# A local attention stage written out in one order per engine

**Profile.** How to read it: one execution, slowest core, us unless ns; L and a number is a source line. 1 busy time by engine, 2 the same in 40 slices (tenths; PEclk the granted TensorE clock), 3 DMA queues, 4 the chain that set the end, 5 groups by cost and what they waited for, 6 DMA issues and landing times.

```text
span 218.5 us, 4392 instructions; the slowest of 8 cores (216.6 to 218.5 us)
## 1 busy us (share of the span) xinstructions
PE 185.9 (85%) x1726; PEld 125.6 (57%) x1726; DVE 147.8 (68%) x368; ACT 83.9 (38%) x169; POOL 84.1 (38%) x110
## 2 busy tenths in 40 slices
PE   4878878688999778988698487999999998799992
PEld 2477655455755565646477123454445667688892
DVE  7789744739677757667427748888888756463263
ACT  3034672333603622236221576567776510010000
POOL 8966235799310110000011028677779760100002
PEclk9999988999999979999769967999999999999999
DMA  6999991000000000000000000000000000000000
GB/s 125 246 222 322 354 316 64 0 3 4 3 0 0 0 4 0 3 0 3 0 0 3 0 0 3 0 1 3 0 1 0 3 0 0 3 0 0 0 3 24
DMA packets 2036, 9.37 MB, mean 43 GB/s; under 512 B 224, under 2 KB 864, under 8 KB 1760
## 3 DMA queue, kind: packets, MB, share of 16 engines
q1 hardware_dynamic: 2016, 9.09, 14.5%
HBM read 8.96 MB, written 0.13 MB: 42 GB/s over the span
## 4 chain that ended last, share of the span: by engine, by line
PE 63%; DVE 21%; ACT 6%; issue 4%; DMA 2%; POOL 1%; SPq 1%; POOLq 0%; DVEq 0%; ACTq 0%
PE PS L813 7%; PE PS L925 6%; PE PS L803 4%; PE PS L488 4%; PE PS L804 4%; PE PS L575 2%; PE PS L940 2%; DVE NMP L1412 2%; DMA R<-in_rows 2%; PE PS L462 2%; PE PS L829 2%; PE PS L785 2%; PE PS L492 2%; PE PS L405 2%; PE PS L432 2%
## 5 line engine op out<-in xcount | busy, mean ns | idle before, releaser
L1195 POOL TENSOR_TENSOR SM<-SM,powm 128x1 f32<-128x1 f32 (+2 forms) x12 | 7.3, 609 | 55.7 <-DVE SM L1352 55.7
L1794 DVE TENSOR_REDUCE NMW<-PS 128x1 f16<-128x512 f32 x32 | 20.7, 686 | 7.6 <-PE PS L785 7.1
L968 ACT ACTIVATE AREA<-PS,LN_LIFT 128x512 f32<-128x512 f32 (+1 forms) x24 | 14.8, 632 | 22.2 <-PE PS L466 14.7
L1319 POOL TENSOR_TENSOR VP<-VP,AREA 128x512 f32<-128x512 f32 x16 | 20.3, 1269 | 7.3 <-ACT AREA L1136 6.5
L1136 ACT ACTIVATE AREA<-PS,LN_LIFT 128x512 f32<-128x512 f32 x32 | 20.3, 684 | 7.0 <-PE PS L804 4.0
L416 PE MATMUL PS<-identb 128*128 128x128 bf16 x246 | 20.2, 248 | 2.7 <-POOL identb L1180 2.1
L416 PEld LDWEIGHTS PS<-identb 128*128 128x128 bf16 x246 | 18.6, 114 | 4.1 <-POOL identb L1180 2.1
L1412 DVE TENSOR_REDUCE NMP<-PS 128x4 f16<-128x512 f32 (+2 forms) x24 | 14.1, 623 | 4.3 <-PE PS L433 4.2
L1194 POOL TENSOR_TENSOR SM<-SM,powm 128x1 f32<-128x1 f32 x2 | 1.1, 550 | 41.3 <-DVE SM L1352 41.3
L1800 DVE RECIPROCAL V<-PS 128x256 f32<-128x256 f32 x8 | 14.0, 1756 | 2.9 <-PE PS L822 2.6
L813 PE MATMUL PS<-AREA,VX 128*64 128x256 f32 x128 | 15.6, 386 | 0.0
(11 more groups left out here) (306 smaller groups left out, 413.7 us busy)
## 6 DMA issues: line engine op xcount, KB each, us to landing
W<-in_w SPq DMA_DIRECT2D x1, 3460.0 KB, 29.1
W<-in_w SPq DMA_DIRECT2D x1, 1888.0 KB, 19.1
AREA<-in_convrows SPq DMA_DIRECT2D x1, 768.0 KB, 12.9
AREA<-in_w SPq DMA_DIRECT2D x1, 512.0 KB, 7.9
R<-in_rows SPq DMA_DIRECT2D x1, 512.0 KB, 10.0
W<-in_w SPq DMA_DIRECT2D x1, 416.0 KB, 13.4
W<-in_w SPq DMA_DIRECT2D x1, 259.0 KB, 7.0
W<-in_w SPq DMA_DIRECT2D x1, 256.0 KB, 3.9
```

Source lines behind the costliest of these rows:

```text
L968: f(PN[:, n % RING, 0:HG * nq], bank(4 + n % 2, 0, HG * nq), func, scale=scale, bias=bias).then_inc(*did("p"))
L1319: g_.tensor_tensor(XS[:, c % 2], XS[:, c % 2], PX[:, c % 2, kt], ALU.add).then_inc(*did("xadd" if kt == NK - 1 else None))
L1794: v.tensor_reduce(NMW[:, c, m:m + 1], bank(1 + n % 2 if n else 3), AX.X, ALU.max, negate=True).then_inc(*did("xmax"))
```

**Old kernel.**

| | us |
|---|---|
| time, median of 2 runs | 220.74 (220.28 to 221.2) |
| profiled execution, own time | 220.27 |
| its span on the slowest core (core 7) | 218.5 |
| spans of the 8 cores | 216.6 to 218.5 |
| TensorE busy in the span | 185.9 (85%) |
| VectorE busy | 147.8 (68%) |
| ScalarE busy | 83.9 (38%) |
| GpSimd busy | 84.1 (38%) |

**Computes.**

```python
def local_window_attn(Q, K, V):               # window W = 32
    sc = einsum('bhnid,bhnjd->bhnij', Qb, Kw) / sqrt(D)   # Kw: this block of keys and the one before
    p = softmax(where(mask, sc, -inf), axis=-1)
    return einsum('bhnij,bhnjd->bhnid', p, Vw)

lat = x.reshape(B, N_LATENTS, chunk, C).mean(axis=2)      # 64 latents
q, k, v    = x @ wq, x @ wk, x @ wv
gq, gk, gv = x @ wgq, lat @ wgk, lat @ wgv
local  = local_window_attn(q, k, v)                       # 16 heads
remote = softmax(gq @ gk.T / sqrt(8) + mask) @ gv @ r_out_w
# each gated by a sigmoid of x's values with gate_local_w, gate_remote_w
y = (gate_local * local + gate_remote * remote) @ w_out
# then x + y, layer norm, and a cross attention of 16 heads of width 64
```

**Patch.** The loop is taken away for this attention alone, and each engine's stream is written out. Both tiles' queries and keys are projected ahead of the first maxima; the latent projections come ahead of the first scores, in bank 7; both key stacks go to bank 6, with a wait for its reader; each tile's values and gates have a bank of their own. VectorE's copy of the cross attention's values moves to ScalarE. The eleven warming products ahead of the values are gone. `weigh` calls stand in runs, and the latent steps of the two tiles apart from each other. In the diff below, unchanged arguments of the mapping are shortened.

```diff
-    ('ffn', 1): 18, ('ffn', 2): 24, ('window', 0): 8, ('window', 4): 11, ('to_wide', 0): 8, ...
+    ('ffn', 1): 18, ('ffn', 2): 24, ('window', 0): 8, ('to_wide', 0): 8, ...
-PE_20, PE_21 = (0, 1, 1, 2, 3, 4, 5, 5), (1, 3, 4, 4, 6, 12)
-ACT_20, ACT_21 = (0, 1, 1, 2, 5), (0, 1, 4, 12)
-DVE_20, DVE_21 = (0, 2, 2, 2, 3, 4, 5, 5), (0, 4, 4, 4, 8, 12)
-POOL_21 = (8,)
 # TensorE
             def shift_rows(L, t, g):
-                elif L == 2 and t == 0:
-                    pe.wait_ge(sig["v2"], 1)
-                    pe.wait_ge(sig["gate"], 1)
                 elif L == 2:
-                    pe.wait_ge(sig["gqT"], 1)
+                    pe.wait_ge(sig["v2"], t + 1)
+                    pe.wait_ge(sig["gate"], t + 1)
             def weigh(L, t, i):
-                    if (L, t) == (2, 1):
-                        pe.wait_ge(sig["remT"], 1)
+                    if L == 2:
+                        pe.wait_ge(*((sig["ks2"], 2) if t == 0 else (sig["remT"], 1)))
-            def stacks2(t):
+            def query_stack2(t):
                 pe.wait_ge(sig["qc"], 2 + t + 1)
-                pe.wait_ge(sig["xkv"], 1)
                 stack(t, QUERIES, t).then_inc(sig["q_ps"], 1)
-                if t:
-                    pe.wait_ge(sig["xkl"], 1)
-                stack(6 + t, KEYS_, t).then_inc(sig["k_ps"], 1)
+
+            def key_stack2(t):
+                pe.wait_ge(sig["qc"], 2 + t + 1)
+                pe.wait_ge(*((sig["ks2"], 1) if t else (sig["xkv"], 1)))
+                stack(6, KEYS_, t).then_inc(sig["k_ps"], 1)
             def values2(t):
                 pe.wait_ge(sig["wg"], 1)
-                if t == 0:
-                    pe.wait_ge(sig["q"], 3)
-                else:
-                    pe.wait_ge(sig["qs"], groups_before(2, 0) + NG)
-                mm(bank(0, 0, P), XT[:, tile(t)], weight("v2"), start=True, stop=True)
+                pe.wait_ge(sig["q"], 2 + t + 1)
+                mm(bank(t, 0, P), XT[:, tile(t)], weight("v2"), start=True, stop=True)
...
             def latent_stacks():
                 pe.wait_ge(sig["xp"], 1)
-                pe.wait_ge(sig["q"], 4)
-                mm(PS[0:64, 1, 0:S], weight("gq"), XT[:], start=True, stop=True)
+                pe.wait_ge(sig["xkl"], 1)
+                mm(PS[0:64, 7, 0:S], weight("gq"), XT[:], start=True, stop=True)
...
             def latent_scores(t):
-                if t == 0:
-                    pe.wait_ge(sig["k4_2"], 2)
-                else:
-                    pe.wait_ge(sig["v2"], 2)
-                    pe.wait_ge(sig["gate"], 2)
+                if t:
+                    pe.wait_ge(sig["qs"], groups_before(2, 0) + NG)
-            for n, step in enumerate([x_transpose(0), queries_keys2(0), x_transpose(1),
-                                      stacks2(0), values2(0)] + lead(2, 0)):
-                keep_warm(("window", n))
-                step()
-            attention(2, 0, [queries_keys2(1), stacks2(1), latent_stacks, values2(1), maxima(2, 1, 0),
-                             latent_scores(0), ahead(2, 1, 0), latent_scores(1)], PE_20)
-            attention(2, 1, [both(latent_transpose), both(latent_weigh), both(latent_back), latent_out]
-                            + to_wide(0)[1:], PE_21)
+            keep_warm(("window", 0))
+            x_transpose(0); queries_keys2(0); x_transpose(1); key_stack2(0)
+            latent_stacks(); query_stack2(0); queries_keys2(1); values2(0)
+            maxima_scores(2, 0, 0); maxima_scores(2, 0, 1); query_stack2(1); key_stack2(1)
+            shift_rows(2, 0, 0); maxima_scores(2, 0, 2); latent_scores(0); scores(2, 0, 0)
+            maxima_scores(2, 0, 3); shift_rows(2, 0, 1); values2(1); shift_rows(2, 0, 2)
+            weigh(2, 0, 0); shift_rows(2, 0, 3); scores(2, 0, 1); scores(2, 0, 2)
+            maxima_scores(2, 1, 0); maxima_scores(2, 1, 1); scores(2, 0, 3)
+            latent_scores(1); latent_transpose(0); shift_rows(2, 1, 0)
+            maxima_scores(2, 1, 2); maxima_scores(2, 1, 3); scores(2, 1, 0); scores(2, 1, 1)
+            latent_weigh(0); maxima_scores(2, 1, 4); shift_rows(2, 1, 1); maxima_scores(2, 1, 5)
+            latent_transpose(1); scores(2, 1, 2); maxima_scores(2, 1, 6); scores(2, 1, 3)
+            latent_back(0); latent_weigh(1); maxima_scores(2, 1, 7); shift_rows(2, 1, 2)
+            weigh(2, 0, 1); weigh(2, 0, 2); shift_rows(2, 1, 3); latent_back(1)
+            scores(2, 1, 4); scores(2, 1, 5); latent_out(); weigh(2, 0, 3)
+            weigh(2, 1, 0); weigh(2, 1, 1); weigh(2, 1, 2); weigh(2, 1, 3)
+            out_project(2, 0); scores(2, 1, 6); scores(2, 1, 7)
+            weigh(2, 1, 4); weigh(2, 1, 5); weigh(2, 1, 6); weigh(2, 1, 7)
+            transpose_tile(XN, 0, "xnT_ps", "xn", 1)
 # ScalarE
+            act.wait_ge(sig["single_ps"], SINGLE_PS["xv"])
+            f(VX[:], bank(6, 0, NK * XD).rearrange("p (k d) -> p k d", k=NK), ACT.Copy).then_inc(*did("xkv"))
             copy_xT(5, 0); high_parts2(0); copy_xT(6, 1); copy_queries(0, 3, 0)
-            gates2(0)
-            attention(2, 0, [high_parts2(1), copy_queries(1, 4, 1), latent_queries, gates2(1), latent_exp(0)], ACT_20)
-            attention(2, 1, [latent_exp(1), both latent_copy, both latent_back, normed(0)], ACT_21)
+            high_parts2(1); latent_queries(); gates2(0); copy_queries(1, 4, 1)
+            weights(2, 0, 0); weights(2, 0, 1); gates2(1); weights(2, 0, 2); latent_exp(0)
+            weights(2, 0, 3); latent_copy(0); latent_exp(1); weights(2, 1, 0); weights(2, 1, 1)
+            latent_copy(1); weights(2, 1, 2); latent_back(0); weights(2, 1, 3); latent_back(1)
+            weights(2, 1, 4); weights(2, 1, 5); weights(2, 1, 6); weights(2, 1, 7); normed(0)
 # VectorE
-            for t in range(NT):
-                norm_apply(X, Y, (t,), norms[3, t], "x3")
-            wide_values()
-            low_parts2(0); wide_keys(); keys2(0); values2(0); lead(2, 0)
-            attention(2, 0, [sums_and_low_parts, keys2(1), latent_stacks, values2(1), maxima(2, 1, 0),
-                             latent_less_max(0), ahead(2, 1, 0), latent_less_max(1)], DVE_20)
-            attention(2, 1, [gates, third_out(0), remote, nothing] + to_wide(0)[1:], DVE_21)
+            norm_apply(X, Y, (0,), norms[3, 0], "x3"); wide_keys(); chunk_sums(0)
+            norm_apply(X, Y, (1,), norms[3, 1], "x3"); low_parts2(0); chunk_sums(1)
+            keys2(0); head_stacks(2, 0, KS); latent_stacks(); low_parts2(1); values2(0)
+            max_unit(2, 0, 0); max_unit(2, 0, 1); keys2(1); shift(2, 0, 0); max_unit(2, 0, 2)
+            latent_max(0); shift(2, 0, 1); max_unit(2, 0, 3); shift(2, 0, 2)
+            head_stacks(2, 1, KS); shift(2, 0, 3); values2(1); latent_less(0); gates()
+            max_unit(2, 1, 0); max_unit(2, 1, 1); latent_max(1); shift(2, 1, 0); latent_less(1)
+            max_unit(2, 1, 2); max_unit(2, 1, 3); latent_norm(0); shift(2, 1, 1)
+            max_unit(2, 1, 4); max_unit(2, 1, 5); max_unit(2, 1, 6); latent_norm(1)
+            max_unit(2, 1, 7); shift(2, 1, 2); shift(2, 1, 3)
+            remote(); third_out(0); residual(2, 0); second_norm(0)
```

More of the change, by code:

```diff
@@ L91 @@
     'start': 10, ('qkv', 1): 1, ('stacks', 0): 28, ('stacks', 1): 1, (0, 0, 0): 49, (0, 0, 1): 8, (0, 0, 5): 8,
-    ('ffn', 1): 18, ('ffn', 2): 24, ('window', 0): 8, ('window', 4): 11, ('to_wide', 0): 8, ('to_wide', 1): 4, ('to_wide', 2): 34,
+    ('ffn', 1): 18, ('ffn', 2): 24, ('window', 0): 8, ('to_wide', 0): 8, ('to_wide', 1): 4, ('to_wide', 2): 34,
     'norm': 34,
@@ L678, in queries_keys2 @@
                 mm(bank(t, 2 * P, P), weight("k2"), XT[:, tile(t)], start=True, stop=True).then_inc(sig["qc_ps"], 1)
-            def stacks2(t):
+            def query_stack2(t):
                 pe.wait_ge(sig["qc"], 2 + t + 1)
-                pe.wait_ge(sig["xkv"], 1)
                 stack(t, QUERIES, t).then_inc(sig["q_ps"], 1)
-                if t:
-                    pe.wait_ge(sig["xkl"], 1)
-                stack(6 + t, KEYS_, t).then_inc(sig["k_ps"], 1)
+            def key_stack2(t):
+                pe.wait_ge(sig["qc"], 2 + t + 1)
+                pe.wait_ge(*((sig["ks2"], 1) if t else (sig["xkv"], 1)))
+                stack(6, KEYS_, t).then_inc(sig["k_ps"], 1)
             def values2(t):
                 pe.wait_ge(sig["wg"], 1)
-                if t == 0:
-                    pe.wait_ge(sig["q"], 3)
-                else:
-                    pe.wait_ge(sig["qs"], groups_before(2, 0) + NG)
-                mm(bank(0, 0, P), XT[:, tile(t)], weight("v2"), start=True, stop=True)
+                pe.wait_ge(sig["q"], 2 + t + 1)
+                mm(bank(t, 0, P), XT[:, tile(t)], weight("v2"), start=True, stop=True)
                 for a in range(2):
-                    ins = mm(bank(0, P + a * P, P), WGT[:, a, :], XT[:, tile(t)], start=True, stop=True)
+                    ins = mm(bank(t, P + a * P, P), WGT[:, a, :], XT[:, tile(t)], start=True, stop=True)
                 ins.then_inc(sig["v2_ps"], 1)
```

(180 more changed lines are left out.)

8 lines of the change are left out of this document (removed).

**Estimate beforehand.** TensorE was taken to bound the stage, though not by its work alone; savings of 4 (end), 1 (start) and 1.5 us (middle) sum to 6.5, so 220.7 us becomes 214.2, between 209.0 and 219.0.

**Outcome.** The kernel now needs 3.9% less time.

The changed kernel takes 212.75 us, the median of 11 runs (211.91 to 213.99), against 221.4 us before, the median of 10 runs (220.28 to 222.86): ratio 0.9606, 95% interval 0.957 to 0.9642, so 8.7 us less. The profiled execution has a span of 212.0 us on core 1, the slowest, and 207.1 to 212.0 us over the eight cores. TensorE is busy 183.1 us (86%), VectorE 147.0, ScalarE 84.0, GpSimd 84.1: 8.7 us have gone, and hardly any work with them.

The account below looks back on a forecast made before the run.

Parts of the forecast that it names:

- The end is poor, 4 us go.: Stage's end, 104 to 112 us: TensorE busy 5.88 of 8 us; spread latent steps and late value products save 4 us.
- The start gives 1 us.: Stage's start: warming products (1.17 us) go, projections take their place, VectorE's chain to the first maximum stays; 1 us saved.
- The middle is nearly full and can give little: 1.5 us of gaps.: Stage's middle, from 92 us: TensorE busy 7.24 of 8 us; earlier stacks and latents close perhaps 1.5 us of gaps.
- The rival: Stage's start: lower clock some 10 us longer costs about 6 us; 221 or 225 us (within 2% 0.26, slower 0.07).
- The clock from 104 to 112 us: Stage's end: granted clocks of 0.82 and 0.50; the needed work there estimated at about 4 us at full clock.

**Why the prediction was right in its direction and short in its sum.**

The kernel went from 221.4 to 212.75 us (ratio 0.9606, interval 0.957 to 0.9642). **The main cause is the new order of the streams, TensorE's above all**: what VectorE and ScalarE wait for now comes first, and what nobody waits for yet fills the waits at the stage's end. It shows in three parts, none of which is the whole. Built up from the kernel before, by ratios times 221.4 us: the new start alone 2.1 us (0.9905); the latent steps of the two tiles apart and ahead of tile 0's output on top 3.3 us (0.9755 together); and the rest, chiefly the value products held back behind the products for the maxima, 3.3 us (0.9606). The intervals of the two kernels in between are 0.004 and 0.006 to either side, about 1 us, so the split is rough, but taking either of two parts away from the changed kernel alone gives the same picture: 216.67 us with the latents in a row, 216.66 us with the value products one by one, each about 3 us slower by the ratios.

Point by point:

- **"The end is poor, 4 us go."** Right in mechanism, a little small. From the last maximum to tile 0's norm the stage took 11.71 us and takes 6.91: 4.8 us. The latents did wait in a row. What the prediction did not see in its rows is why the 1.76 us wait was there: VectorE normed the latents behind tile 0's reciprocal, gate and product. With those two steps swapped and nothing else, the kernel before got 2.1 us faster and its end 3.5 us shorter on a core at full clock.
- **"The start gives 1 us."** Wrong in place. The start, up to the first maximum, got 0.4 us longer (6.26 to 6.69): TensorE makes the second tile's and the latents' projections there. The warming products were priced at 1.17 us from the slowest core, the only one of eight whose start lay below full clock; putting them back into the changed kernel made its start 0.15 us longer. The gain from the new start comes later; alone it shortened the middle by 2.6 us, and the kernel by 2.1 us.
- **"The middle is nearly full and can give little: 1.5 us of gaps."** This is the step that failed. From the first maximum to the last the stage went from 19.45 to 15.21 us, 4.2 us. Two errors lie in it. The gaps were larger than read: TensorE was busy 17.06 us of 19.46, so 2.4 us could be closed, and all were (15.21 of 15.21 after). And only the gaps were counted, as if the work in the middle were fixed: 1.85 us of TensorE's busy time left it, when the projections went to the start and three value products to the end. The prediction saw both moves, but it booked them where the work arrives and not where it leaves. With the value products put back one by one, three more of them stood in the middle at about 0.66 us each, TensorE was again busy all of it, and the middle took 17.27 us; the end, with fewer of them, stayed at 6.90 us. The Trainium skill's page "Perfetto Trace Analysis", section "Identifying the Most-Contended Engine", says that TensorE's matmul busy share is not a good measure of how close one is to the roofline; this kernel agrees in so far as a value product took 0.66 us alone and 0.46 us in a run, with TensorE busy throughout in both.
- **The rival: without warming products the start stays at the clock's lower level, at a cost of about 6 us.** It did happen, in small: after, five of eight cores show a fall between 76 and 84 us, and their stages are 30.0 to 31.0 us long instead of 28.8. That is 1.2 to 2.2 us and not 6. Putting the eleven products back gave 215.38 us with an interval (0.9588 to 0.9742) that holds the changed kernel's ratio, and in its profile one core of eight fell at the start instead of five; in all profiled kernels 2 of 24 cores fell there with the products and 18 of 40 without. That speaks for the rival's cause, not proven by one execution each, while its price was far too high.
- **The clock from 104 to 112 us.** Before, it lay between 0.50 and 0.82 in each four microseconds on all eight cores; 1.22 us for a projection that takes 0.70 at full clock. After, no core falls between 84 and 112 us. It is a follower of the wait and not the cause by itself: with the latents in a row again the wait of 1.77 us returned and TensorE was busy 1.8 to 2.2 us of the four from 100 us on on every core, but the clock fell after it on three of eight, and a core without a fall still had an end of 9.42 us against 6.91; a core with one had 10.7 to 10.9 us.
- **The size.** 214.2 us was forecast against 212.75, inside the range of 209 to 219. The terms 4, 1 and 1.5 us were measured as 4.8, -0.4 and 4.2, so it is partly luck that the sum is only 2.2 us short: the start's error of 1.4 us offsets half of the middle's of 2.7 us.

What was not tried: the two halves of the last part, the held back value products and the places of the maxima and shifts, were not separated in the old loops. Nor was the new start taken apart (earlier projections, banks, the copy moved to ScalarE).

**What to carry to other kernels.**

Where a stage has a product that another engine waits for and one that nobody waits for yet, issue the first and keep the second for the next wait, even if it has been ready for microseconds: here, putting ready value products ahead of those for the maxima cost 3 to 4 us with the same work. A stretch in which TensorE looks 90% busy can still lose a fifth of its time: half by closing gaps, half because work can move to where TensorE would have waited. So when work moves, count it where it leaves as well as where it arrives. And when a row of small steps waits, look at the order on the engine that releases it: swapping two VectorE steps was worth 2.1 us.

**What the runs showed of the hardware.**

- The eight cores run the same program, yet TensorE's granted clock falls at different places on them. After the change the stage takes 28.8 us on three cores and up to 31.0 us on others in one execution, and the spans go from 207.1 to 212.0 us, with mean clocks from 0.991 to 0.960. As the slowest core counts, the time keeps most of a loss that one core still has: with the norms alone moved, the stage was 3.5 us shorter on three of the four cores read and 1.5 us on the fourth (38.1 to 36.6), and the kernel was 2.1 us faster.
- After the same idle stretch (TensorE busy 1.8 to 2.2 us of the 4 from 100 us on, with the latents in a row) three cores spent most of the next four microseconds at the lower level (mean 0.57 to 0.62) and five stayed at 1.00. The Trainium skill's page "TensorE: Matmul & The Clock Gate", section "What's actually happening", states two rates, 1.2 and 2.4 GHz; the windows of 0.50 and 1.00, and 16 stack products that spanned 1.89 us at the start and 1.07 us later on core 7 in the kernel before, agree with that.
- The next stage has falls of its own, before and after: before, the clock was 0.50 to 0.59 from 124 to 128 us on seven of eight cores; after, 0.50 to 0.69 from 116 to 120 us on seven of eight. What follows the transposition of tile 0's norm took 103.4 to 104.5 us before and 102.3 to 104.8 us after, and tile 0's transposition at the stage's start came at 75.6 to 76.9 us before and 75.6 to 77.1 us after. So the stage's 8.6 us and the kernel's 8.7 us agree less closely core by core: core 4's stage became 8.6 us shorter and its span 6.5 us.
